# VectorE's attention loop written out, and the lookup stage reordered, in a two-block kernel

### Which function is being tuned?

```python
x = x + layernorm(attn(layernorm(x)))        # x: 1 x 4096 x 256, float32
x = x + layernorm(ffn(layernorm(x)))

# attn: 16 heads of 16, full softmax over 4096 keys
scores = einsum('bqhd,bkhd->bhqk', q, k) * 16 ** -0.5
out = einsum('bhqk,bkhd->bqhd', softmax(scores), v).reshape(B, N, C)
return out @ w_proj + b_proj

# ffn(h): lookup of 8 out of 1024 values for each row
scores = (h @ q_proj_w.T @ router_w.T) @ (aux_keys @ router_w.T).T / sqrt(48) + reliability_mask
top_scores, top_idx = top_k(scores, 8)
agg = sum over k of softmax(top_scores)[k] * aux_values[top_idx[k]]
normalized_var = log1p(var(h)) / (mean(log1p(var(h))) + 1e-6)
learned = gelu(h @ unc_w1.T + unc_b1) @ unc_w2.T + unc_b2
uncertainty = clip(0.5 * normalized_var + 2.5 * sigmoid(learned), 0, 5)
return h + sigmoid(gate_w1 * uncertainty + gate_bias) * agg
```

### Which lines change?

VectorE's loops over heads are replaced by straight code for each iteration. In the lookup, ScalarE copies the transposed weights of a tile before the exponentials of a later one. Chunks 0 to 3 (before: 0 and 1) are projected in the last attention iteration, the other four during the lookups of the first four chunks. The results are made over the lookups of the last four chunks, the gates in three batches instead of two. The last chunk's result is made in two pieces of two tiles, and VectorE makes the very last addition. The scores of tile 0 get a pair of banks of their own.

```diff
-            with dve.Fori(0, AHEAD) as c:
+            for c in range(AHEAD):
                 row_max(c, range(16), None, 0)
             row_max(AHEAD, range(LEAD), None, 0)
-            row_max(AHEAD, range(LEAD, LEAD + 32), 0, 0, PAIRS - 1, H - 1)
-            with dve.Fori(0, H - 1) as h:
-                for j in range(PAIRS):
-                    row_max(h * (2 * PAIRS) + (2 * j + 2 + AHEAD), range(LEAD, LEAD + 32), h * PAIRS + (j + 1), (j + 1) % 2, j, h)
-            row_max((ITS - 3) * 2 + AHEAD, range(LEAD, LEAD + 32), ITS - 3, 1, 0, H - 1)
-            row_max((ITS - 2) * 2 + AHEAD, range(LEAD, 32), ITS - 2, 0, 1, H - 1)
+            for it in range(ITS - 1):
+                h, j = (it - 1) // PAIRS % H, (it - 1) % PAIRS
+                row_max(it * 2 + AHEAD, range(LEAD, LEAD + 32 if it < ITS - 2 else 32), it, it % 2, j, h)
...
+        def sc_banks(n):
+            first = 0 if n == 0 else 4 if n % 2 else 6
+            return ps[:, first:first + 2, :]
+
+        PIECES = [(c, 0, TPC) for c in range(NC - 1)] + [(NC - 1, 0, 2), (NC - 1, 2, TPC)]
+        GATES = [(0, NC // 2 + 1), (NC // 2 + 1, NC - 1), (NC - 1, NC)]
...
@@ TensorE, last iteration: what follows which step
-                   {2: transpose_weights, 6: route_weights,
-                    10: lambda: attn_transpose(0, w3_e, 4),
-                    13: lambda: project_out(0, 0, 2, w3_e, 5),
-                    14: lambda: project_out(0, 1, 3, comb_used, ITS + CREDIT[comb_used]),
-                    16: lambda: attn_transpose(1, aT_ready, 1),
...
-                    22: lambda: attn_transpose(2, aT_ready, 2),
-                    27: lambda: norm_transpose(0, aT_ready, 3),
-                    30: lambda: route(0, y_evac, 4)})
+                   {2: transpose_weights, 5: route_weights,
+                    7: lambda: attn_transpose(0, w3_e, 4),
+                    9: lambda: project_out(0, 0, 2, w3_e, 5),
+                    10: lambda: project_out(0, 1, 3, comb_used, ITS + CREDIT[comb_used]),
+                    11: lambda: attn_transpose(1, aT_ready, 1),
...
+                    21: lambda: project_out(3, 0, 2, y_evac, 5),
+                    22: lambda: project_out(3, 1, 3, y_evac, 6),
+                    23: lambda: attn_transpose(4, aT_ready, 4),
+                    25: lambda: norm_transpose(0, aT_ready, 5),
+                    27: lambda: route(0, y_evac, 8),
+                    30: lambda: lookup_scores(0)})
...
@@ ScalarE, the chunks of the lookup
-            for c in range(NC - 2):
+            for c in range(NC - 1):
                 n = c * TPC
                 move_wT(n)
+                move_hT(c + 1)
...
                 exponentials(n + 2)
-                if c > 0:
-                    move_hT(c + 1)
                 move_wT(n + 1)
                 move_ru(c + 1)
-                if c + 3 < NC:
-                    move_aT(c + 3)
+                if c + 5 < NC:
+                    move_aT(c + 5)
+                gelu(c + 1)
...
                 exponentials(n + 3)
-                gelu(c + 1)
                 move_wT(n + 2)
...
@@ VectorE, the last chunk
+            n = 7 * TPC
+            tile_turn(n)
             result(5)
-            keep_agg(n + 2)
+            take_top(n + 2)
+            tile_turn(n + 1)
+            gate_argument(2)
+            take_top(n + 3)
+            tile_turn(n + 2)
             result(6)
-            keep_agg(n + 3)
+            gate_value(2)
+            tile_turn(n + 3)
             result(7)
+            keep_agg(NT - 1)
+            result(8)
+            c, lo, hi = PIECES[-1]
+            dve.wait_ge(out_done[c % 2], 16 * (c // 2))
+            dve.wait_ge(z_ready, len(PIECES))
+            dve.tensor_tensor(res[c % 2][:, lo:hi, :], o2[c % 4][:, lo:hi, :], x_sb[:, TPC * c + lo:TPC * c + hi, :],
+                              ALU.add).then_inc(last_ready, 1)
```

More of the change, by code:

```diff
@@ L331, in _ @@
                 sp.dma_start(dst, src, allow_slow_non_contiguous=True).then_inc(w3_in, 16)
-            for c in range(NC):
-                sp.wait_ge(res_ready, c + 1)
-                sp.dma_start(out_t[:, TPC * c:TPC * (c + 1), :], res[c % 2]).then_inc(out_done[c % 2], 16)
+            for p, (c, lo, hi) in enumerate(PIECES):
+                if p < NC:
+                    sp.wait_ge(res_ready, p + 1)
+                else:
+                    sp.wait_ge(last_ready, 1)
+                sp.dma_start(out_t[:, TPC * c + lo:TPC * c + hi, :], res[c % 2][:, lo:hi, :]).then_inc(out_done[c % 2], 16)
             for b in range(2):
-                sp.wait_ge(out_done[b], 16 * (NC // 2))
+                sp.wait_ge(out_done[b], 16 * sum(c % 2 == b for c, _, _ in PIECES))
         @block.gpsimd
@@ L465, in _, with result_powers, add_result @@
                 normed_variance(c)
-            def result_powers(c):
+            def result_powers(p):
+                c, lo, hi = PIECES[p]
                 b = c % 4
-                pool.wait_ge(o_var, c + 1)
+                pool.wait_ge(o_var, p + 1)
                 pool.sem_inc(pool_passed, 1)
[L472 to L480, removed]
+                pool.tensor_scalar(veps[:, lo:hi], o_mv[:, b, lo:hi, 1], EPS, None, ALU.add).then_inc(o_pow, 1)
+                pool.wait_ge(o_pow, p * 2 + 1)
+                pool.tensor_tensor(o_rstd[:, b, lo:hi], veps[:, lo:hi], minus_half[:, lo:hi], ALU.pow).then_inc(o_pow, 1)
+                pool.wait_ge(o_pow, p * 2 + 2)
+                pool.tensor_tensor(o_shift[:, b, lo:hi], o_nmean[:, b, lo:hi], o_rstd[:, b, lo:hi],
+                                   ALU.mult).then_inc(o_rs, 1)
+            def add_result(p):
+                c, lo, hi = PIECES[p]
+                pool.wait_ge(z_ready, p + 1)
                 if c >= 2:
@@ L483, in add_result @@
                 pool.sem_inc(pool_passed, 1)
-                pool.tensor_tensor(res[c % 2], o2[c % 4], x_sb[:, TPC * c:TPC * (c + 1), :], ALU.add).then_inc(res_ready, 1)
+                pool.tensor_tensor(res[c % 2][:, lo:hi, :], o2[c % 4][:, lo:hi, :], x_sb[:, TPC * c + lo:TPC * c + hi, :],
+                                   ALU.add).then_inc(res_ready, 1)
             result_powers(0)
[L487 to L490, removed]
+            for p in range(1, len(PIECES)):
+                result_powers(p)
+                add_result(p - 1)
         @block.scalar
@@ L633, in log_variance, with gate_exp, normalise @@
                 act.activation(lv, hvar, ACT.Ln, bias=1.0).then_inc(lv_ready, 1)
-            def gate_exp(of, after, n):
+            def gate_exp(batch, of, after, n):
+                lo, hi = (TPC * c for c in GATES[batch])
                 act.wait_ge(after, n)
[L638 to L643, removed]
+                act.activation(gtmp[:, lo:hi], of[:, lo:hi], ACT.Exp, scale=-1.0).then_inc(g_e, 1)
+            def normalise(p):
+                c, lo, hi = PIECES[p]
+                act.wait_ge(o_rs, p + 1)
+                for i in range(lo, hi):
                     last = act.activation(o2[c % 4][:, i, :], o2[c % 4][:, i, :], ACT.Identity,
@@ L646, in normalise @@
                 last.then_inc(z_ready, 1)
+            exponentials(0)
             gelu(0)
-            exponentials(0)
-            move_hT(1)
             exponentials(1)
-            for c in range(NC - 2):
+            for c in range(NC - 1):
                 n = c * TPC
                 move_wT(n)
+                move_hT(c + 1)
+                if c == 4:
+                    log_variance()
+                    gate_exp(0, learned, l_ready, GATES[0][1])
                 exponentials(n + 2)
-                if c > 0:
-                    move_hT(c + 1)
@@ L658, in _ @@
                 move_wT(n + 1)
                 move_ru(c + 1)
-                if c + 3 < NC:
-                    move_aT(c + 3)
+                if c + 5 < NC:
+                    move_aT(c + 5)
+                gelu(c + 1)
+                if c == 4:
+                    gate_exp(0, gate, g_a, 1)
+                if c == 6:
+                    gate_exp(1, gate, g_a, 2)
                 exponentials(n + 3)
-                gelu(c + 1)
                 move_wT(n + 2)
+                if c == 5:
+                    normalise(0)
@@ L665, in _ @@
+                if c == 6:
+                    normalise(3)
                 exponentials(n + 4)
                 move_wT(n + 3)
+                if c == 5:
+                    normalise(1)
+                    gate_exp(1, learned, l_ready, GATES[1][1])
+                if c == 6:
+                    normalise(4)
                 exponentials(n + 5)
-            n = (NC - 2) * TPC
-            log_variance()
-            gate_exp((0, n + TPC, learned), l_ready, NC - 1)
+                if c == 5:
+                    normalise(2)
@@ L672, in _ @@
+            n = (NC - 1) * TPC
             move_wT(n)
+            normalise(5)
+            gate_exp(2, learned, l_ready, GATES[2][1])
             exponentials(n + 2)
-            move_hT(NC - 1)
             move_wT(n + 1)
```

(234 more changed lines are left out.)

38 lines of the change are left out of this document (15 added, 23 removed).

### Where does the old version spend its time?

The page is one execution under the profiler, slowest core; times in us unless marked ns, Lnnn a source line. Parts: engine busy times, 40 slices in busy tenths (PEclk is TensorE's granted clock), DMA queues, the critical chain, the costliest instruction groups (busy, mean ns, idle before and its releaser), DMA issues.

```text
span 3174.0 us, 70092 instructions
## 1 busy us (share of the span) xinstructions
PE 3089.4 (97%) x26937; PEld 1350.9 (43%) x26937; DVE 2817.1 (89%) x3041; ACT 2494.2 (79%) x4537; POOL 250.9 (8%) x795
## 2 busy tenths in 40 slices
PE   8999999999999999999999999999999999999996
PEld 4544343434334343434343434343433334446764
DVE  5599999999999999999999999999999999937667
ACT  6288888888888888888888888888888888873344
POOL 2400000000000000000000000000000000000004
PEclk9799999999999999999999999999999999999898
DMA  7320201010101101010101010101010101000001
GB/s 262 56 41 1 41 2 38 5 31 11 28 15 21 21 15 28 11 31 5 38 2 41 2 41 2 38 5 35 8 31 11 25 18 31 1 1 1 1 1 53
DMA packets 27437, 83.46 MB, mean 26 GB/s; under 512 B 4641, under 2 KB 15633, under 8 KB 24018
## 3 DMA queue, kind: packets, MB, share of 16 engines
q1 hardware_dynamic: 26818, 77.84, 10.5%
q0 software_dynamic: 272, 1.05, 0.1%
HBM read 57.90 MB, written 20.97 MB: 25 GB/s over the span
## 4 chain that ended last, share of the span: by engine, by line
PE 91%; DVE 5%; issue 3%; ACT 1%; POOL 0%; DMA 0%; DVEq 0%; POOLq 0%; ACTq 0%
PE ps L1114 41%; PE ps L1123 36%; PE ps L1090 3%; PE ps L1311 2%; PE ps L1049 2%; DVE partial L777 1%; PE ps L1133 1%; PE ps L1063 1%; PE ps L1290 1%; PE ps L1256 1%; PE ps L1141 1%; DVE stats L707 1%; PE ps L1041 1%; DVE q_raw L841 1%; DVE q_raw L838 1%
## 5 line engine op out<-in xcount | busy, mean ns | idle before, releaser
L777 DVE TENSOR_REDUCE partial<-ps 128x1 f32<-128x1024 f32 x2048 | 2480.4, 1223 | 169.6 <-PE ps L1090 148.0
L556 ACT ACTIVATE work<-ps 128x512 f32<-128x512 f32 x4096 | 2210.6, 596 | 390.5 <-PE ps L1114 191.3
L1090 PE MATMUL ps<-k_stack,q_stack 48*128 48x512 f32 x4096 | 1538.7, 455 | 24.6 <-DVE partial L777 24.6
L1114 PE MATMUL ps<-q_stack,k_stack 64*128 64x512 f32 x4096 | 1521.3, 450 | 1.2 <-ACT work L556 1.2
L1123 PE MATMUL ps<-work,v_head 128*32 128x256 f32 x16384 | 1307.1, 394 | 0.0
L1114 PEld LDWEIGHTS ps<-q_stack,k_stack 64*128 64x128 f32 x4096 | 635.2, 185 | 809.1 <-ACT work L556 666.3
L1090 PEld LDWEIGHTS ps<-k_stack,q_stack 48*128 48x128 f32 x4096 | 636.8, 188 | 73.1 <-DVE partial L777 67.8
L1123 PEld LDWEIGHTS ps<-work,v_head 128*32 128x32 f32 x16384 | 331.0, 108 | 706.6 <-ACT work L556 578.8
L412 POOL CAST nm_parts<-negmax 128x4 bf16<-128x4 f32 x128 | 24.7, 193 | 2316.4 <-DVE negmax L784 2316.4
L1311 PE MATMUL ps<-k_raw,q_raw 128*128 128x256 f32 x512 | 140.3, 436 | 22.0 <-DVE attn L858 12.6
L1311 PEld LDWEIGHTS ps<-k_raw,q_raw 128*128 128x128 f32 x512 | 111.3, 222 | 54.8 <-ACT q_raw L628 19.9
(11 more groups left out here) (126 smaller groups left out, 1044.2 us busy)
## 6 DMA issues: line engine op xcount, KB each, us to landing
k_stack<-qk_parts SPq DMA_DIRECT2D x96, 256.0 KB, 4.1
q_stack<-qk_parts SPq DMA_DIRECT2D x96, 256.0 KB, 4.1
qk_parts<-qk_part SPq DMA_DIRECT2D x32, 512.0 KB, 2.8
x_sb<-L_attn_x SPq DMA_DIRECT2D x8, 512.0 KB, 10.9
out<-k_raw SPq DMA_DIRECT2D x4, 512.0 KB, 3.0
out<-v_head SPq DMA_DIRECT2D x4, 512.0 KB, 2.9
k_raw<-L_ffn_aux_values SPq DMA_DIRECT2D x1, 1024.0 KB
work<-L_attn_w_qkv POOLq DMA_DIRECT2D x1, 768.0 KB, 7.6
```

The source lines that it names most:

```text
L556: act.activation(probs[:, g % DEPTH, a, :], ps[:, bank, :], ACT.Exp, scale=SCALE).then_inc(exp_done, 1)
L777: dve.tensor_reduce(partial[:, k // 4, k % 4:k % 4 + 1], ps[:, 2 * slot:2 * slot + 2, :], AX.XY, ALU.max).then_inc(max_used, 1)
L1090: last = pe.matmul(ps[:, 2 * slot + e, :], q_stack[HALF:HALF + ROWS, b1, c * CH + (k // 4) * P:c * CH + (k // 4 + 1) * P], k_stack[HALF:HA ...
L1114: pe.matmul(ps[:, bank, :], k_stack[0:HALF, b, P * g:P * (g + 1)], q_stack[0:HALF, b, at:at + CH], start=True, stop=True).then_inc(s_ready, 1)
```

### How long did it take before?

| | |
|---|---|
| median of three runs | 3169.71 us |
| the profiled execution | 3175.9 us, span 3174.0 us |
| TensorE (PE) matmuls, busy | 3089.4 us, 97% |
| VectorE (DVE) busy | 2817.1 us, 89% |
| ScalarE (ACT) busy | 2494.2 us, 79% |
| mean granted TensorE clock | 0.974 |

### What was predicted before the run?

The prediction took attention, where TensorE and VectorE alternate and lost VectorE time shows, and the end behind the last lookup to count: 3169.7 - 41 (jumps) - 14 (end) = 3115 us, range 3097 to 3138.

### Did it help?

New time over old: 0.982, so faster.

| | before | after |
|---|---|---|
| median | 3171.66 us (4 runs, 3169.53 to 3176.52) | 3114.26 us (4 runs, 3113.32 to 3119.04) |
| ratio | | 0.982, 95% interval 0.9803 to 0.9837 |
| profiled execution | 3175.9 us, span 3174.0 us | 3113.32 us, span 3111.5 us |
| mean granted TensorE clock | 0.974 | 0.985 |

The account below looks back on a forecast made before the run.

Parts of the forecast that it names:

- The jump: VectorE's loop over heads in attention: each of 14 jumps back loses 2.9 us, all on the path; removing them gives 41 us.
- The strongest way to a slower kernel: VectorE's long straight code is fetched late, 32 stalls of 2.9 us replacing 14: +52 us, 3208 us; slower given 0.04.
- at some jumps: In attention, TensorE's granted clock falls to 0.50 for some microseconds after certain jumps back of VectorE's loop.
- The end: The stretch behind the last lookup: spread results and a smaller last result together give 14 us.
- "0 us" for projecting two more chunks in the last iteration: Last attention iteration: projecting there moves TensorE work without removing it, TensorE being nearly full in both places; gain 0 us.
- 8 of the 10.1 us of waits and 2 us of slow matmuls: Ahead of the last aggregates: results spread over four chunks save this much of TensorE's waits for VectorE and slow matmuls.
- "4 us" for the smaller last piece: Behind the last aggregate: a last result of two tiles instead of four shortens the closing chain by an estimated 4 us.

### Why was the prediction right in its sum, and wrong in its terms for the end?

The prediction was 3115 us, from 41 us for the jumps of VectorE's loop and 14 us for the end of the kernel; measured were 3114.26 us. The main cause of the 57.4 us is the written-out loop. With it alone the kernel took 3125.35 us beside 3170.1, which is 44.8 us less; with everything but it, 3158.23 beside 3166.81, which is 8.6 us less.

**The jump, right.** The prediction read 2.9 us for each of 14 jumps from the period of a head, 167.2 us against four undisturbed iterations of 164.3. With twice the iterations in the loop's body, a loop of seven turns with six jumps back, and waits on registers all along, the last row maximum came 20.4 us earlier and the kernel took 3145.53 us, 24.6 less; each jump that was left cost 3.1 us. With no jump it came 41.4 us earlier. VectorE stands still while TensorE works on what it has, then TensorE runs dry. The chain of waits of the kernel before, at one jump (start, duration, what; L918 is the loop's line, DVEq VectorE's sequencer):

```profile
1207.36 0.05 DVE partial L777
...
1207.45 0.06 DVEq L918
1207.51 2.78 issue
1210.30 0.09 DVEq L918
...
1210.43 0.07 DVE partial L777
```

For 2.78 us the sequencer waits for nothing that the profile shows. VectorE still finishes what stands ahead, and its own gap is 1.84 us. The chain of the kernel before has 14 such pieces of 2.7 to 3.0 us in attention, that of the kernel with six jumps has six, and that of the changed kernel has none.

The packets of instruction queue 14 fit a fetch at each jump. There were 136 with 14 jumps, 112 with six and 83 with none, and in each of the 14 and of the six waits just one packet of this queue moved, with one or two more in the 3 us behind it. At the jump above, from 1206 to 1213 us:

```profile
q14 instruction: 2, 0.02, 0.9%
```

The Trainium skill (Runtime: NRT & Kernel Launch, Instruction fetch mechanics) says that a taken branch to a page outside the window has to fetch it by DMA before execution goes on, while straight code is fetched ahead; by these counts and stalls, the trace agrees. The strongest way to a slower kernel that the prediction named was long straight code fetched late (3208 us). No such stall appears: all 62 periods of attention up to 2720.76 us took 41.0 to 41.4 us.

The 2.9 us are an average, and the jump itself is only half of it. Measured from one division to the next (the line of `rinv`), and less the 41.07 us of an undisturbed iteration, four of the 14 jumps cost 1.5 to 1.7 us, seven 3.0 to 3.3 us and three 4.3 to 4.6 us. Behind the first four the granted clock stayed at 1.00. Behind the others it fell to 0.50 for some microseconds. The prediction named this fall "at some jumps"; it came at ten of 14.

**The end, 14 us forecast, 8.6 to 11.1 us measured.** The end is what follows the last row maximum: the last attention iteration, the lookups, and the closing, which is all behind the last aggregate (an aggregate is the sum over values of one tile). 8.6 us is what all else gives with the loop kept, 11.1 us is 3125.35 - 3114.26, what it gives on top of the written-out loop. Of its terms:

- "0 us" for projecting two more chunks in the last iteration fails as far as the runs tell. That the work only moves held for the iteration itself, which grew from 71.0 to 81.5 us. But with all of the change kept save that the results were made late, over the last two chunks, the lookups took 274.6 us against 294.3 with the loop alone changed, 19.7 us less, for 10.5 us more ahead of them. That is 9.2 us net in the traces, and by the medians the kernel took 7.5 us less (3117.83 against 3125.35). The projections were not moved alone, since the gates' batches, the scores' banks, the split last result and the order on ScalarE came with them in that run; so it is shown that a gain lies in these together, and not which part brings how much.
- 8 of the 10.1 us of waits and 2 us of slow matmuls, by spreading the results over four chunks, fails in its mechanism. The waits for VectorE went, 12.6 us to none, but those for ScalarE rose from 9.4 to 17.8 us. With the results put back late, the two came to 12.5 and 5.1 us, so the spreading took nothing off their sum (17.6 against 17.8), and the lookups were 5.9 us shorter, not longer. The step overlooked that ScalarE normalises those results in order with the copies that TensorE waits for. ScalarE's and TensorE's timelines of the changed kernel show it, ahead of the last aggregate:

```profile
3093.18 2.08 ACT L659 ACTIVATE work<-work,q_raw 128x256 f32<-128x256 f32 x4 [5.66 <-POOL q_raw L486]
3095.16 1.00 ACT L641 ACTIVATE q_raw<-ps 128x1024 f32<-128x1024 f32 x1
```

```profile
3091.13 1.04 PE L1336 MATMUL ps<-ident,k_raw 128*128 128x128 f32 x8
```

  The transposed weights are there at 3092.2 us. ScalarE copies them only at 3095.16, for it stands idle for 5.66 us until GpSimd has the statistics of a result, and then normalises that result's four tiles first. TensorE waits for 4.04 us.

  The slow matmuls stayed as well: the last aggregate took 6.27 us, at a granted clock of 0.50 for its first 2.8 us and 0.66 behind that. What spreading does bring is at the other end: a closing of 9.0 us, where late results queue at GpSimd's additions and make it 17.3. Together it brought 2.4 us in the traces (373.4 against 371.0) and 3.6 us in the medians, whose executions overlap.
- "4 us" for the smaller last piece was mis-sized. With the last result in one piece the closing took 14.4 us against 9.0, so the split and the last addition on VectorE are worth 5.4 us in the trace; the medians differ by 9.5 us.

That the sum came within 1 us is in part luck. Some 9 us came where nothing was forecast, the 10 us of the spread results shrank to 2.4 to 3.6, and the loop alone brought 44.8 us by the medians where 41 were forecast.

**What the traces alone would have misled to.** Between the two profiled executions, the part behind the last row maximum shrank by 20.8 us. About half of that is no work of the change: unchanged code took 391.8, 384.1 and 381.2 us there in three executions, with 0.90 granted in a stretch of one where the others had 1.00. Against the 381.2 us with the loop alone written out, 10.2 us are left, which agrees with the 8.6 and 11.1 us of the medians.

### What carries over to other kernels?

Where a loop's period is longer than the sum of its iterations, look at the jump: the price is per jump, so a body of more iterations makes it rarer and straight code takes it away, provided that the engine is on the path. Before work is spread out to relieve one engine, follow it through every engine that touches it; a two-operation step on the next in-order engine can hold up the very release that one wanted earlier. Unchanged stretches of two profiles should be compared first, as they tell how much of a difference is the clock.

### What did the hardware show that was not expected?

The price of a jump on VectorE did not grow with the length of the body: 2.9 us on average with 128 row maxima in it and 3.1 us with 256. But a loop of 16 row maxima showed next to none of it: VectorE stood idle for 0.34 us at its jump instead of 1.8 us. Lengths between 16 and 128 were not tried.

A short stall of TensorE costs more than itself. At the jump near 1041 us of the kernel before TensorE was idle for about 1.3 us (0.92 and 0.40), after which the granted clock was 0.50 from 1045 to 1051 us. Near the jump at 1210 us it stayed at 1.00. Stretches of the two: length, busy us (instructions) of PE, PEld, DVE, ACT and POOL, granted clock, DMA share, GB/s.

```profile
1045.00:1051.00 6.00, 6.00 (x41) 2.00 (x40) 3.11 (x4) 2.46 (x5) 0.00 (x0) 0.50 0.00 0
```

```profile
1205.00:1216.00 11.00, 9.65 (x94) 4.05 (x91) 8.64 (x8) 8.73 (x18) 0.00 (x0) 1.00 0.25 51
```

At 0.50, which is 1.2 GHz, TensorE no longer kept VectorE busy, which then stood idle for 1.82 and 0.94 us more. All jumps of two kernels, in VectorE's loop of attention:

| granted clock in the 16 us from the jump on | cost of the jump, us | before (14 jumps) | half as many turns (6 jumps) |
|---|---|---|---|
| 1.00 | 1.5 to 1.7 | 4 | 1 |
| 0.89 | 3.0 to 3.4 | 7 | 4 |
| 0.79 | 4.3 to 4.6 | 3 | 1 |

So the clock, and not the sequencer's wait, makes the difference between a jump of 1.5 us and one of 4.6 us: the sequencer waited 2.7 to 3.0 us at all of them. What decides whether the clock falls was not tried. The mean granted clock of the profiled executions went from 0.974 to 0.985 with the jumps and their stalls gone, and to 0.986 with the loop alone written out; the kernel before profiled again had 0.976.
